# Causal mask added in 32-row strips, with a new order of work on two engines

## The diff under test

Three things change. The mask matmul of a diagonal block becomes four, each with 32 columns of the identity as weights, and so 32 output partitions, and 32 columns per head: only the 32 x 32 blocks on the diagonal. The blocks above them are masked by three extra contraction rows (96 to 99, and 97 to 100 for the transposed scores) in the score matmuls, filled once by GpSimd and two DMAs. VectorE divides ahead of the step's first maximum instead of behind it, and ScalarE rounds tile 5 ahead of tile 3, and rounds the keys after the second exponential of the step instead of after the third and tile 1's rounding.

```diff
+    STRIP = 32
+    STRIPS = 128 // STRIP
+    KF = KR + TB * (STRIPS - 1)
+    KM = KF + 1
...
-        ROUNDED = (1, 2, 0, 4, 3, 5)
+        ROUNDED = (1, 2, 0, 4, 5, 3)
...
+            def strip_rows():
+                sp.wait_ge(rows_step, 8)
+                sp.dma_start(q_stack[KR:KF, :, :, :, :].rearrange("p r c g t -> p (r c g) t"),
+                             q_rows[:, None, :].to_broadcast([KF - KR, R * CYC * G, T])).then_inc(rows_ld, 16)
...
                 if live(s - 5, looped):
+                    leading(s - 5, 5)
                     leading(s - 5, 3)
-                    leading(s - 5, 5)
                 if live(s - 4, looped):
                     exponent(s - 4, 0)
                     exponent(s - 4, 1)
-                if live(s - 4, looped):
-                    exponent(s - 4, 2)
-                    leading(s - 4, 1)
                 b = s
                 if live(b, looped) and b >= OPENED:
                     key_lead(b, o, w, looped)
                 if live(s - 4, looped):
+                    exponent(s - 4, 2)
+                    leading(s - 4, 1)
                     exponent(s - 4, 3)
...
                 for u in range(8):
+                    if u == 0 and live(s - 6, looped) and not at_end(s - 5, looped):
+                        divide(s - 6)
                     if u < SU and live(s - 3, looped):
                         maxima(s - 3, u)
...
+                def strip_masks(at, mask):
+                    for j in range(STRIPS):
+                        strip = slice(STRIP * j, STRIP * j + STRIP)
+                        last = mm(at[strip, :, strip], identb[:, strip], mask[:, :, strip], start=False, stop=True)
+                    return last
+
                 def scores(b, u):
...
-                        mm(at[:, width * i:width * i + width], q_stack[0:KR, r, c, g, 128 * blk:128 * blk + 128], k_stack[0:KR, g, kc, 0:width],
+                        mm(at[:, width * i:width * i + width], q_stack[0:KF, r, c, g, 128 * blk:128 * blk + 128], k_stack[0:KF, g, kc, 0:width],
                            start=(i == 0), stop=False)
-                    mm(at[:, :].rearrange("p (h k) -> p h k", k=width)[:, :, 128 * blk:128 * blk + 128], identb[:, :], causal[:, 0:n, :],
-                       start=False, stop=True).then_inc(s_ps, 1)
+                    last = strip_masks(at[:, :].rearrange("p (h k) -> p h k", k=width)[:, :, 128 * blk:128 * blk + 128], causal[:, 0:n, :])
+                    last.then_inc(s_ps, 1)
...
-                        mm(at[:, :].rearrange("p (h q) -> p h q", h=2)[:, :, 0:128], identb[:, :], causal_t[:, :, :],
-                           start=False, stop=True).then_inc(st_ps, 1)
+                        strip_masks(at[:, :].rearrange("p (h q) -> p h q", h=2)[:, :, 0:128], causal_t[:, :, :]).then_inc(st_ps, 1)
```

More of the change, by code:

```diff
@@ L45, in layernorm_mla_attention_times_routed_ffn_gate @@
     KR = 3 * L
-    KM = KR + 1
+    STRIP = 32
+    STRIPS = 128 // STRIP
+    KF = KR + TB * (STRIPS - 1)
+    KM = KF + 1
+    ABOVE = 65504.0
     SU = 6
@@ L73, in layernorm_mla_attention_times_routed_ffn_gate @@
         causal_t = sb("causal_t", [128, 2, 128], bf16)
+        q_rows = sb("q_rows", [KF - KR, T], f16)
+        k_rows = sb("k_rows", [KM - KR, T], f16)
         ones_row = sb("ones_row", [1, 128])
@@ L168, in layernorm_mla_attention_times_routed_ffn_gate @@
         pool_set, pool_const = sem("pool_set"), sem("pool_const")
+        rows_step, rows_ld = sem("rows_step"), sem("rows_ld")
         dve_const = sem("dve_const")
@@ L313, in _ @@
             load_x(1, 0, x1_ld, 1)
+            def strip_rows():
+                sp.wait_ge(rows_step, 8)
+                sp.dma_start(q_stack[KR:KF, :, :, :, :].rearrange("p r c g t -> p (r c g) t"),
+                             q_rows[:, None, :].to_broadcast([KF - KR, R * CYC * G, T])).then_inc(rows_ld, 16)
+                sp.dma_start(k_stack[KR:KM, :, :, :].rearrange("p g c t -> p (g c) t"),
+                             k_rows[:, None, :].to_broadcast([KM - KR, G * CYC, T])).then_inc(rows_ld, 16)
             def step1(s, o, w, looped):
+                if not looped and s == 6:
+                    strip_rows()
                 b = s + 2
@@ L346, in stack_max @@
                             sp.wait_ge(m_row_ok, b + o + 1)
-                        sp.dma_start(q_stack[KR:KM, :, b % CYC, g, :],
+                        sp.dma_start(q_stack[KF:KM, :, b % CYC, g, :],
                                      m_row[R * g:R * g + R, :]).then_inc(m_stacked[b % 2][g], 16)
@@ L437, in _, with strips @@
             nc.gpsimd.tensor_copy(identb[:, :], ident[:, :]).then_inc(pool_const, 1)
+            def strips(at, keep_from, slope, sign, fill):
+                return nc.gpsimd.affine_select(out=at, in_=at, compare_op=ALU.is_ge, fill=fill, base=keep_from,
+                                               pattern=[[sign, 128]], channel_multiplier=slope)
+            q_half, k_half = [[rows[:, 128 * j:128 * j + 128] for j in range(TB)] for rows in (q_rows, k_rows)]
+            top = STRIPS - 1
+            nc.gpsimd.memset(q_rows[:, :], ABOVE)
+            nc.gpsimd.memset(k_rows[:, :], 0.0).then_inc(rows_step, 1)
+            pool.wait_ge(rows_step, 1)
+            strips(q_half[0], 0, -STRIP, 1, 0.0)
+            strips(q_half[1], STRIP * top, -STRIP, 1, 0.0).then_inc(rows_step, 1)
+            strips(k_half[0], STRIP - 1, STRIP, -1, -ABOVE)
+            strips(k_half[1], STRIP * (1 - top) - 1, STRIP, -1, -ABOVE).then_inc(rows_step, 1)
+            pool.wait_ge(rows_step, 3)
+            strips(q_half[0], STRIP - 1, STRIP, -1, 0.0).then_inc(rows_step, 1)
+            strips(q_half[1], STRIP * (1 - top) - 1, STRIP, -1, 0.0).then_inc(rows_step, 1)
+            nc.gpsimd.affine_select(out=k_half[1], in_=k_half[1], compare_op=ALU.is_ge, fill=0.0, base=-top,
+                                    pattern=[[0, 128]], channel_multiplier=1).then_inc(rows_step, 1)
+            pool.wait_ge(rows_step, 6)
+            for j in range(TB):
+                nc.gpsimd.affine_select(out=k_half[j], in_=k_half[j], compare_op=ALU.is_ge, fill=M_UNIT, base=KF - KR - 1,
+                                        pattern=[[0, 128]], channel_multiplier=-1).then_inc(rows_step, 1)
             pool.wait_ge(last_step, 2)
@@ L816, in _ @@
             nc.vector.memset(ones_all[:, :], 1.0)
-            nc.vector.memset(wkd_parts[:, :, G * L:128], 0.0)
-            nc.vector.memset(k_stack[KR:KM, :, :, :], M_UNIT).then_inc(dve_const, 1)
+            nc.vector.memset(wkd_parts[:, :, G * L:128], 0.0).then_inc(dve_const, 1)
             dve.wait_ge(ld_router, 80)
@@ L927, in step2 @@
                             remainder(s - 5, t)
-                    if u == 0 and live(s - 6, looped):
+                    if u == 0 and live(s - 6, looped) and at_end(s - 5, looped):
                         divide(s - 6)
@@ L1176, in scores @@
                     if b == 0 and u == 0:
+                        pe.wait_ge(rows_ld, 32)
                         pe.wait_ge(h_ok, B)
```

## The computation

```python
x = L0_attn_x                       # 32 sequences x 256 tokens x 128, float32
xn = _layernorm(x)
q = (xn @ wq)                       # 8 heads of 128, 2 key/value groups
k = (xn @ wk_down) @ wk_up          # latent width 32 per group
v = (xn @ wv_down) @ wv_up
scores = einsum('bqhrd,bkhd->bhrqk', q, k) * scale
scores = where(causal, scores, finfo.min)
s = softmax(scores) @ v, then @ wo
g = silu(ffn(xn))                   # one of 8 experts per sequence
out = x + s * g
```

## Where the time went without the edit

| | |
|---|---|
| median of 3 runs | 407.67 us (405.9 to 409.04) |
| the profiled execution: time, span | 407.25 us, 405.5 us |
| TensorE matmul busy | 376.2 us, 93% |
| VectorE busy | 333.8 us, 82% |
| ScalarE busy | 318.7 us, 79% |
| GpSimd busy | 286.9 us, 71% |
| share of the chain that ended last | PE 74%, DVE 8%, ACT 5%, issue 4% |

### One profiled run, no edit

How to read it: one execution, slowest core, us unless ns; L and a number is a source line. 1 busy time by engine, 2 the same in 40 slices (tenths; PEclk the granted TensorE clock), 3 DMA queues, 4 the chain that set the end, 5 groups by cost and what they waited for, 6 DMA issues and landing times.

```text
span 405.5 us, 15079 instructions
## 1 busy us (share of the span) xinstructions
PE 376.2 (93%) x4786; PEld 316.4 (78%) x4786; DVE 333.8 (82%) x857; ACT 318.7 (79%) x719; POOL 286.9 (71%) x367
## 2 busy tenths in 40 slices
PE   5999799999976999999999999999999999999664
PEld 1888799999954688788888888888888888877444
DVE  3549999999686888888889988889979998888562
ACT  1347588788747899898999989999899989988670
POOL 4226566777305688788888888888888888888550
PEclk9889999999999999999999999999999999999988
DMA  8435345555433333334352343433433334332101
GB/s 243 146 117 178 128 164 183 188 183 190 128 82 89 88 95 80 87 87 120 76 130 85 88 114 93 109 85 88 119 104 92 92 87 124 92 99 77 51 6 53
DMA packets 50971, 45.05 MB, mean 111 GB/s; under 512 B 5955, under 2 KB 40564, under 8 KB 50932
## 3 DMA queue, kind: packets, MB, share of 16 engines
q1 hardware_dynamic: 47666, 42.39, 37.2%
q10 hardware_dynamic: 3266, 2.16, 1.9%
HBM read 11.80 MB, written 4.19 MB: 39 GB/s over the span
## 4 chain that ended last, share of the span: by engine, by line
PE 74%; DVE 8%; ACT 5%; issue 4%; SPq 3%; DMA 3%; POOL 2%; ACTq 0%; DVEq 0%; POOLq 0%
PE bank L1182 9%; PE bank L1052 6%; PE bank L1165 6%; PE bank L1209 6%; PE bank L1030 6%; PE bank L1184 5%; PE bank L1233 4%; PE bank L1235 4%; PE bank L1234 4%; PE bank L1157 3%; PE bank L1210 3%; PE bank L1213 3%; PE bank L1040 3%; ACT big L624 2%; PE bank L978 2%
## 5 line engine op out<-in xcount | busy, mean ns | idle before, releaser
L499 POOL TENSOR_TENSOR big<-big 128x512 f16<-128x512 f32 x124 | 151.0, 1218 | 36.4 <-ACT big L624 23.0
L899 DVE TENSOR_REDUCE neg_max<-bank 128x2 f32<-128x512 f32 (+1 forms) x192 | 130.4, 683 | 13.7 <-PE bank L1184 12.1
L615 ACT ACTIVATE big<-bank 128x512 f32<-128x512 f32 x192 | 108.0, 587 | 27.6 <-PE bank L1210 21.8
L624 ACT CAST big<-big 128x512 f16<-128x512 f32 x192 | 111.4, 615 | 0.0
L1182 PE MATMUL bank<-k_stack,q_stack 96*128 96x128 f16 (+1 forms) x512 | 72.4, 245 | 5.5 <-DVE neg_max L899 2.9
L1233 PEld LDWEIGHTS bank<-v_w,big 128*128 128x128 f16 x768 | 60.7, 96 | 15.9 <-issue 7.3
L1233 PE MATMUL bank<-v_w,big 128*128 128x33 f16 x768 | 64.7, 178 | 7.3 <-DVE xn L913 5.0
L1235 PE MATMUL bank<-v_w,big 128*128 128x33 f16 x768 | 64.6, 178 | 0.0
L1234 PE MATMUL bank<-v_w,big 128*128 128x32 f16 x768 | 64.6, 178 | 0.0
L892 DVE TENSOR_TENSOR big<-big 128x512 f16<-128x512 f32 x68 | 55.1, 813 | 8.3 <-ACT big L624 6.3
L1234 PEld LDWEIGHTS bank<-v_w,big 128*128 128x128 f16 x768 | 59.4, 96 | 0.9
(11 more groups left out here) (171 smaller groups left out, 782.4 us busy)
## 6 DMA issues: line engine op xcount, KB each, us to landing
big<-big SPq DMA_DIRECT2D x32, 321.0 KB, 2.7
q_stack<-q_hi SPq DMA_DIRECT2D x64, 128.0 KB, 2.6
x_in<-L_attn_x SPq DMA_DIRECT2D x32, 128.0 KB, 2.2
q_stack<-q_lo SPq DMA_DIRECT2D x64, 64.0 KB, 2.2
x_in<-L_attn_x SPq DMA_DIRECT2D x16, 256.0 KB, 2.8
out<-zth SPq DMA_DIRECT2D x15, 256.0 KB, 2.9
v_w<-v_all SPq DMA_DIRECT2D x16, 132.0 KB, 2.1
k_stack<-k_parts SPq DMA_DIRECT2D x30, 64.0 KB, 2.1
```

What stands on the lines that cost most here:

```text
L499: nc.gpsimd.tensor_tensor(p_lo[:, b % 2, t, :], probs[:, t, :], p_hi[:, b % 2, t, :], ALU.subtract).then_inc(lo_rest, 1)
L615: nc.scalar.activation(probs[:, t, :], bank[4 + t % 2][:, :], ACT.Exp).then_inc(exp_ok, 1)
L624: nc.scalar.copy(p_hi[:, b % 2, t, :], probs[:, t, :]).then_inc(p_hi_ok, 1)
L899: nc.vector.tensor_reduce(neg_max[:, b % 2, blk, R * g + heads.start:R * g + heads.stop], bank[2 + u % 2][:, :].rearrange("p (h k) -> p h ...
```

## Expected

TensorE's queue, busy all 8.30 us of a period, was taken to set the time; borders add 2.0 us, strips save 0.9, plus 1.0 a period, about 30 us in 32 sequences, some hidden at the ends: 436 us, range 395 to 445.

## On the chip

Slower: a run takes 10.2% more time than it did.

The changed kernel takes 447.9 us (median of four runs, 447.18 to 451.87) against 406.78 us (median of four): 1.1023 times as long, with a 95% interval of 1.0939 to 1.1107. The times given are medians of all runs, while the ratios compare the fast runs alone, so a ratio can differ a little from the quotient of two medians. The direction was forecast, the size was not: 436 us was expected, and 447.9 lies above the range.

The account below looks back on a forecast made before the run.

Parts of the forecast that it names:

- What bounds the kernel: Stage two: TensorE is busy for all 8.30 us of a period, ScalarE 7.64, so TensorE's queue sets the time.
- Four strips run abreast: Masks on TensorE: four quarter-width pieces run together, so masks shrink to about a quarter, saving 0.9 us a period.
- A border costs 0.1 us: TensorE between full-width matmuls and strips: the array empties, 0.1 us each way; twenty borders a period add 2.0 us.
- Plus 1.0 us a period, about 30 us in all, some of it hidden at the ends: Stage two: borders' 2.0 us less 0.9 saved, in a period of 8.3, over 32 sequences.
- The new orders and the extra rows matter little: VectorE and ScalarE orders matter little while TensorE is longer; extra contraction rows stream no more columns, filled beside the loads.
- The way to the other side: Border mostly hidden: TensorE about 7.5 us, ScalarE's 7.64 takes over, period near 7.9, about 396 us; faster by over 1%: 0.30.
- The rival that fell: Masks on TensorE: four weight loads and matmuls instead of one cost the 41 us; raised after the trace, no chance given.

## Review

### Why the direction was right and the size too small

The main cause is the borders. A border is the passage between TensorE's full-width matmuls and a mask's four 32-column strips, or back; each visit to the strips has two. It costs about 0.10 us on the way in and 0.12 on the way out: the records show a gap between the matmuls there, and no weights loaded ahead across it. That the array empties before its division changes is the reading that fits; the records do not show the array itself. There are 20 borders in a period, which is one sequence's share of the second stage. With the masks whole again and all else as changed the kernel took 408.4 us, where the kernel before took 408.08 in the same comparison; with the same strips in seven visits a period instead of ten it took 431.66 us instead of 447.9.

**What bounds the kernel.** The prediction said that TensorE's queue is busy all of the 8.30 us of a period and sets the time. Right: TensorE is busy 33.38 of 33.51 us in four periods before and 38.26 of 38.70 after.

**Four strips run abreast.** Right. All four weight loads of a set (the four strips of one mask) together take 0.10 us, and a second set issued right behind a first one costs its columns alone, 0.03 us for 64 and 0.05 for 128. The Trainium skill, TensorE: Matmul & The Clock Gate, Part 3, says that such column tiles run at the same time, a few nanoseconds apart; the records agree, with 0.21 us for a whole set as for one strip. Ten masks of about 1.3 us a period became columns of 8 x 0.03 + 2 x 0.05, about 0.3 us.

**A border costs 0.1 us.** This came from sixteen f32 matmuls with 32-column weights in the kernel's start, where the distance to the full-width neighbours on either side was 0.21 instead of 0.11 us. The mechanism was right, and it holds between dense f16 and bf16 matmuls: 0.10 us on the way in, 0.12 on the way out. The Trainium skill, TensorEngine Tiling (Array Packing), "Key Properties", says that changing the tiling mode drains TensorE; the idle 0.2 us of the load path ahead of a set agrees.

**Plus 1.0 us a period, about 30 us in all, some of it hidden at the ends.** This is the step that failed, in the size of its terms. The sum was 2.0 us for borders less 0.9 saved on the masks. Two slips in it cancel: three quarters of 1.3 is 1.0, not 0.9, and 2.0 less 0.9 is 1.1, not 1.0. Measured, twenty borders come to 10 x 0.22 = 2.2 us, against a saving of 1.0: plus 1.2. Then TensorE's idle time grew from 0.13 to 0.44 us in four periods, about 0.1 us a period that the sum had put at nothing. Together 1.3, and 1.30 is what a period shows (38.70 less 33.51, over four). That is 0.3 us a period more than forecast, about 9 us in all. The other error was the discount for the ends. Nothing was hidden there: all 31 periods between the first and the last sequence's maxima together lost 41.0 us, 1.32 each.

At the start of the second stage there had been something to hide in. In the first four periods TensorE was busy 29.23 of 34.05 us before, and 38.12 of 38.95 after, while the clock granted to it fell from 1.00 to 0.83 on average. The last period went from 9.57 to 11.17 us, with the granted clock at 0.50 from 415 to 420 us of the span, where it had been 1.00 in that period before. As the records read, the lower clock used up the slack at both ends; no run isolated that.

**The new orders and the extra rows matter little.** Right. With strips and the orders of before, four periods took the same 38.70 us; with the new orders and extra rows but whole masks the kernel took 408.4 us, in a comparison where before took 408.08.

**The way to the other side.** It needed the border to be mostly hidden between dense f16 matmuls, and TensorE to fall to 7.5 us a period. It was not hidden at all.

**The rival that fell.** That four instructions in place of one are the cost: four quarter-column matmuls with full-width weights took 411.77 us, 1.0079 of before. A few microseconds may be theirs, not forty. Issuing every set of strips twice took 492.61 us and seemed to speak for it, but in the records a second set cost only its columns; the kernel lost the rest at the turns of its loop, where TensorE stood waiting for nothing that the profile shows.

### What to carry to other kernels

By these prices, splitting a matmul into column strips pays only where the time saved in the array is more than the two borders of a visit, here about 0.22 us together; a mask of 0.11 us that becomes 0.03 cannot earn that, nor can one of 0.22 that becomes 0.05. If strips are used, gather all sets that can run next to each other into one visit. When something is doubled to measure it, look at the turns of a loop before reading the total: the longer body may cost more than the thing that was doubled.

### What the runs showed of the hardware that was not expected

A longer loop body can cost pauses that a shorter one does not have. In four periods, one turn of the loop, the trace of the changed kernel has 633 matmuls and 632 weight loads of TensorE and no pause longer than 0.3 us; with the strips doubled the turn has 790 and 788, TensorE stood still for 5.1 and 1.4 us in it, and 8.7 us a turn were lost beyond the columns. Where between the two the pauses begin was not tried.

The granted clock fell at the start of the second stage, where it had stayed at its full level before. The view by windows, first of the kernel before, then of the changed kernel, then of the run with each mask in four pieces of full width:

```profile
core 0: us, PE busy (x) PEld busy (x) DVE busy (x) ACT busy (x) POOL busy (x), PEclk, DMA share, GB/s
116.00:120.00 4.00, 2.78 (x22) 1.52 (x23) 3.89 (x9) 0.37 (x1) 0.00 (x0) 1.00 0.13 42
120.00:124.00 4.00, 3.38 (x29) 2.04 (x26) 3.27 (x6) 2.29 (x5) 0.00 (x0) 1.00 0.40 88
...
118.51:152.56 34.05, 29.23 (x407) 21.88 (x406) 27.40 (x51) 27.16 (x56) 21.02 (x21) 1.00 0.34 88
```

```profile
116.00:120.00 4.00, 3.28 (x28) 1.56 (x25) 3.73 (x8) 0.37 (x1) 0.00 (x0) 0.65 0.10 34
120.00:124.00 4.00, 4.00 (x36) 1.82 (x33) 2.34 (x5) 1.18 (x2) 0.00 (x0) 0.50 0.52 114
124.00:128.00 4.00, 4.00 (x29) 1.56 (x28) 1.35 (x3) 3.21 (x7) 1.54 (x2) 0.50 0.32 85
...
117.82:156.77 38.95, 38.12 (x525) 22.54 (x523) 27.84 (x52) 27.73 (x56) 20.02 (x22) 0.83 0.31 77
```

```profile
116.00:120.00 4.00, 2.71 (x39) 2.27 (x37) 3.73 (x8) 0.52 (x2) 0.00 (x0) 1.00 0.10 34
120.00:124.00 4.00, 3.16 (x45) 2.24 (x42) 2.90 (x5) 3.13 (x7) 0.37 (x1) 1.00 0.54 121
```

After the change the clock is at its lower level of 1.2 GHz (0.50) for more than ten microseconds, although TensorE was busy 3.16 of the 4 us ahead (112 to 116), against 3.11 before. The four traces with strips all show this fall, beginning between 114 and 120 us; the kernel before, the run with whole masks and the run with four full-width pieces stay at 1.00 there. So it comes with the strips; what about them brings it down was not tried. What it cost is not separated either: the first four periods lost 4.90 us against before, a later four 5.19, but TensorE had 4.8 us idle in the first four before the change and 0.13 in the later ones.

Narrow weights alone do not make a border. In the changed kernel two float32 transposes with 8-column weights start at 254.21 us and the full-width product behind them at 254.43, 0.22 us later; before the change it was 0.21 (253.67 to 253.88).
